# An identity made on GpSimd, one table transfer split in two, and the products of zeros laid anew

**Profiler page.** The page is one execution under the profiler, slowest core; times in us unless marked ns, Lnnn a source line. Parts: engine busy times, 40 slices in busy tenths (PEclk is TensorE's granted clock), DMA queues, the critical chain, the costliest instruction groups (busy, mean ns, idle before and its releaser), DMA issues.

```text
span 143.0 us, 3354 instructions; the slowest of 8 cores (141.6 to 143.0 us)
## 1 busy us (share of the span) xinstructions
PE 129.4 (90%) x1352; PEld 88.1 (62%) x1352; DVE 88.8 (62%) x261; ACT 78.7 (55%) x181; POOL 20.8 (15%) x55
## 2 busy tenths in 40 slices
PE   6999999989877999999889788998996999999890
PEld 2266766947654665679668555785664755456760
DVE  0608999393896875645875776846796961644240
ACT  3235438359615968896939684021814979723150
POOL 8300000002004200202000364000102000134500
PEclk9999999999999999999999999999999999999999
DMA  3999692000000000000000000000000000000000
GB/s 68 200 310 322 208 342 102 5 0 5 2 0 0 5 0 0 5 0 0 0 0 0 5 2 5 0 5 5 0 0 0 0 0 5 0 2 2 0 0 23
DMA packets 2340, 5.81 MB, mean 41 GB/s; under 512 B 507, under 2 KB 1300, under 8 KB 2068
## 3 DMA queue, kind: packets, MB, share of 16 engines
q1 hardware_dynamic: 2324, 5.59, 12.7%
HBM read 5.52 MB, written 0.07 MB: 39 GB/s over the span
## 4 chain that ended last, share of the span: by engine, by line
PE 76%; DVE 13%; ACT 5%; issue 2%; POOL 0%; DVEq 0%; ACTq 0%; POOLq 0%
PE bank L1168 12%; PE bank L1151 9%; PE bank L1340 5%; PE bank L1361 4%; PE bank L1349 4%; PE bank L1163 3%; DVE shift L879 3%; PE bank L1318 3%; PE bank L1172 3%; PE bank L1452 3%; PE bank L1514 3%; PE bank L1231 3%; PE bank L1246 2%; DVE win_probs L928 2%; PE bank L1431 2%
## 5 line engine op out<-in xcount | busy, mean ns | idle before, releaser
L1151 PE MATMUL bank<-zeros 128*128 128x512 bf16 x72 | 22.9, 428 | 1.3 <-POOL zeros L334 1.3
L360 POOL TENSOR_TENSOR X<-X,rows 128x256 f32<-128x256 f32 x6 | 4.4, 726 | 75.3 <-DVE xn L755 75.3
L441 ACT ACTIVATE lnv<-mv,eps 128x2 f32<-128x2 f32 x14 | 4.1, 296 | 20.1 <-DVE mv L750 20.0
L879 DVE TENSOR_REDUCE shift<-bank 128x4 f32<-128x308 f32 x32 | 12.9, 470 | 1.0 <-PE bank L1318 0.9
L1151 PEld LDWEIGHTS bank<-zeros 128*128 128x128 bf16 x72 | 7.4, 112 | 7.9 <-issue 3.7
L1340 PE MATMUL bank<-q_stack,k_stack 100*103 100x256 f32 (+1 forms) x48 | 10.0, 313 | 0.0
L870 DVE SCALAR_TENSOR_TENSOR q_stack<-bank,pack_b,q_stack 32x256 fp32r<-32x256 f32 x16 | 7.1, 477 | 4.5 <-ACT q_stack L512 4.4
L760 DVE TENSOR_TENSOR X<-X,bank 128x256 f32<-128x256 f32 x10 | 4.2, 420 | 8.2 <-PE bank L1172 7.0
L1168 PE MATMUL bank<-xnT_row,pack_b 128*128 128x256 f32 x32 | 7.9, 388 | 1.2 <-ACT xnT_row L454 0.9
L1340 PEld LDWEIGHTS bank<-q_stack,k_stack 100*103 100x103 f32 (+1 forms) x48 | 6.5, 169 | 3.5 <-ACT probs L525 1.5
L525 ACT ACTIVATE probs<-bank,mask_col 103x512 f32<-103x512 f32 (+1 forms) x12 | 7.8, 683 | 1.4 <-PE bank L1340 1.3
(11 more groups left out here) (206 smaller groups left out, 274.9 us busy)
## 6 DMA issues: line engine op xcount, KB each, us to landing
pack_b<-in_pack_b SPq DMA_DIRECT2D x1, 1272.5 KB, 11.3
pack_e<-in_pack_e SPq DMA_DIRECT2D x1, 1038.5 KB, 14.4
pack_a<-in_pack_a SPq DMA_DIRECT2D x1, 709.5 KB, 7.8
pack_c<-in_pack_c SPq DMA_DIRECT2D x1, 514.0 KB, 11.1
pack_d<-in_pack_d SPq DMA_DIRECT2D x1, 481.0 KB, 12.4
pack_a<-in_pack_a SPq DMA_DIRECT2D x1, 400.0 KB, 5.6
pack_m<-in_pack_m SPq DMA_DIRECT2D x1, 328.0 KB, 8.6
X<-in_x SPq DMA_DIRECT2D x2, 128.0 KB, 3.2
```

Source lines behind the costliest of these rows:

```text
L879: dve.tensor_reduce(shift[b][:, c, g, 0:GH], bank[b][g][:, 0:GK].rearrange("p (h k) -> p h k", k=S2), AX.X, ALU.max).then_inc(xa_max[b], 1)
L1151: pe.matmul(target[:, :], zeros[:, 0:P], zeros[:, :], start=True, stop=True)
```

**Starting point.**

| | before |
|---|---|
| time, median of 3 runs | 145.06 us (144.64 to 145.31) |
| profiled execution | 144.75 us, span 143.0 us on its slowest core |
| spans of the 8 cores | 141.6 to 143.0 us, granted clock 0.997 to 1.000 |
| busy, share of the span | PE 90%, PEld 62%, DVE 62%, ACT 55%, POOL 15% |
| products of zeros (L1151) | 72, 22.9 us busy |
| chain of waits, by engine | PE 76%, DVE 13%, ACT 5% |

**Task.**

```python
x = x + _L0_attn_ref(_layernorm(x, axis=-1), ...)    # windowed softmax attention, 16 heads of 8, rotary
x = x + _L0_xattn_ref(_layernorm(x, axis=-1), ctx_1024, ...)
x = x + _L0_ffn_ref(_layernorm(x, axis=-1), ...)     # 128 -> 512 -> 128, gelu
x = x + _L1_attn_ref(_layernorm(x, axis=-1), ...)    # causal linear attention with a gate
x = x + _L1_xattn_ref(_layernorm(x, axis=-1), ctx_1024, ctx_1024, mask_BxS2_bf0, ...)
x = x + _L1_ffn_ref(_layernorm(x, axis=-1), ...)     # base plus an adapter picked by the least reconstruction loss
return x
```

**Modification.** GpSimd makes the identity from a tile of ones with an `affine_select`, and the identity leaves pack a. Cosine and sine are stored by half: the first transfer of pack a has the attention's weights and the small vectors, the second the tables of half 0, the third those of half 1 with the pair mix and `wo`. One semaphore counts GpSimd's constants. The transposes at the start wait for the identity's count and no longer for pack a. The products of zeros are spread over TensorE's order in other numbers and places; the first 14 stay.

```diff
-PACK_A = dict(ident=P, wq=P, wq_sw=P, wk=P, wk_sw=P, wv=KVH * HD, head_mean=P, cos=S, sin=S,
-              mix_d0=P, mix_d1=P, mix=2, wo=P, gain=1, in_group=REP, of_group=NG)
+PACK_A = dict(wq=P, wq_sw=P, wk=P, wk_sw=P, wv=KVH * HD, head_mean=P, gain=1, in_group=REP, of_group=NG,
+              cos0=T, sin0=T, cos1=T, sin1=T, mix_d0=P, mix_d1=P, mix=2, wo=P)
 PACK_B = dict(wq0=NG * P, wk0=NG * SPLIT, wv0=P, wo0=P, wq1=NG * P, wk1=NG * SPLIT, wv1=P, wo1=P, head_of=GH,
...
-        ident = w("a", "ident")
+        ident_all = sb("ident_all", [P, P])
+        ident = ident_all[:, :]
         rows = sb("rows", [P, 4, P])
...
         pack_in = {key: sem(f"pack_{key}_in") for key in packs}
-        tables_in, rows_in, small_in, ctx_in = (sem(n) for n in ("tables_in", "rows_in", "small_in", "ctx_in"))
+        rows_in, small_in, ctx_in = (sem(n) for n in ("rows_in", "small_in", "ctx_in"))
+        tables_in = sems("tables_in")
         SMALL = 16 * 7
...
-        eps_set, ones_set, zeros_set = sem("eps_set"), sem("ones_set"), sem("zeros_set")
-        pad_zero = sem("pad_zero")
+        constants_set = sem("constants_set")
+        ZEROS_SET, EPS_SET, ONE_SET, IDENT_SET, PADS_SET, ONES_SET = 1, 4, 5, 6, 8, 9
         v_room, x_one, shift_set, stack_set = (sems(n) for n in ("v_room", "x_one", "shift_set", "stack_set"))
...
         def _(sp):
-            first = columns(PACK_A)[0]["cos"][0]
-            for b in HALVES:
-                sp.dma_start(X[b][:, :, :], d["x"][T * b:T * (b + 1)].rearrange("(c p) e -> p c e", p=P)).then_inc(x_in[b], 16)
+            first, second = (columns(PACK_A)[0][name][0] for name in ("cos0", "cos1"))
+            sp.dma_start(X[0][:, :, :], d["x"][0:T].rearrange("(c p) e -> p c e", p=P)).then_inc(x_in[0], 16)
+            sp.dma_start(X[1][:, :, :], d["x"][T:2 * T].rearrange("(c p) e -> p c e", p=P)).then_inc(x_in[1], 16)
             sp.dma_start(packs["a"][0][:, 0:first], d["pack_a"][:, 0:first]).then_inc(pack_in["a"], 16)
-            sp.dma_start(packs["a"][0][:, first:], d["pack_a"][:, first:]).then_inc(tables_in, 16)
+            sp.dma_start(packs["a"][0][:, first:second], d["pack_a"][:, first:second]).then_inc(tables_in[0], 16)
+            sp.dma_start(packs["a"][0][:, second:], d["pack_a"][:, second:]).then_inc(tables_in[1], 16)
             sp.dma_start(packs["m"][0][:, :], d["pack_m"]).then_inc(pack_in["m"], 16)
...
         def _(pool):
-            pool.memset(zeros[:, :], 0.0).then_inc(zeros_set, 1)
+            pool.memset(zeros[:, :], 0.0).then_inc(constants_set, 1)
             for i, value in enumerate((1e-5, 1e-6, 4e-5)):
-                pool.memset(eps[:, i:i + 1], value).then_inc(eps_set, 1)
-            pool.memset(xnT_row[:, 0:WIN], 0.0).then_inc(pad_zero, 1)
-            pool.memset(kT_row[:, 0:WIN], 0.0).then_inc(pad_zero, 1)
-            pool.memset(ones[:, :], 1.0).then_inc(ones_set, 1)
-            pool.memset(ones_b[:, :], 1.0).then_inc(ones_set, 1)
+                pool.memset(eps[:, i:i + 1], value).then_inc(constants_set, 1)
+            pool.memset(ones[:, :], 1.0).then_inc(constants_set, 1)
+            pool.wait_ge(constants_set, ONE_SET)
+            pool.affine_select(ident, ones[:, :], [[-1, P]], ALU.is_equal, 0.0, base=0, channel_multiplier=1
+                               ).then_inc(constants_set, 1)
+            pool.memset(xnT_row[:, 0:WIN], 0.0).then_inc(constants_set, 1)
+            pool.memset(kT_row[:, 0:WIN], 0.0).then_inc(constants_set, 1)
+            pool.memset(ones_b[:, :], 1.0).then_inc(constants_set, 1)
             for b in HALVES:
...
                 if (b, ln) == (0, LN_ATT0):
-                    act.wait_ge(eps_set, 3)
+                    act.wait_ge(constants_set, EPS_SET)
                 act.wait_ge(stats_done[b], 2 * NC * (ln + 1))
...
-                return w("a", name)[:, T * b:T * (b + 1)].unsqueeze(1).broadcast_to([P, 2, T])
+                return w("a", f"{name}{b}").unsqueeze(1).broadcast_to([P, 2, T])
...
             def mix_pairs():
-                dve.wait_ge(tables_in, 16)
+                dve.wait_ge(tables_in[1], 16)
                 dve.tensor_scalar(mix_blocks[:, :], w("a", "mix_d0"), w("a", "mix")[:, 0:1], None, ALU.mult
...
             def rotate(b):
-                dve.wait_ge(tables_in, 16)
+                dve.wait_ge(tables_in[b], 16)
                 dve.wait_ge(proj_ps[b], Q0_PS)
...
             def group_gains():
-                dve.wait_ge(tables_in, 16)
+                dve.wait_ge(pack_in["a"], 16)
                 dve.tensor_scalar(gain_group[:, :], w("a", "in_group"), w("a", "gain"), None, ALU.mult).then_inc(gain_set, 1)
...
             def start_warm():
-                pe.wait_ge(zeros_set, 1)
+                pe.wait_ge(constants_set, ZEROS_SET)
                 keep_warm(bank[0][0], WARM_START)
...
                 keep_warm(bank[0][0], 4)
-                pe.wait_ge(pack_in["a"], 16)
+                pe.wait_ge(constants_set, IDENT_SET)
...
             def fold_mix():
-                pe.wait_ge(tables_in, 16)
+                pe.wait_ge(tables_in[1], 16)
                 pe.wait_ge(mix_step, 2)
...
                 else:
-                    pe.wait_ge(pad_zero, 2)
+                    pe.wait_ge(constants_set, PADS_SET)
                 for n in range(NQ):
...
                     pe.wait_ge(mask_set, 1)
-                    pe.wait_ge(ones_set, 2)
+                    pe.wait_ge(constants_set, ONES_SET)
                     pe.wait_ge(pack_in["m"], 16)
...
                 pe.wait_ge(small_in, SMALL)
-                pe.wait_ge(ones_set, 2)
+                pe.wait_ge(constants_set, ONES_SET)
                 pe.wait_ge(x_new[b], ADDED[LN_F1])
...
             transpose_xn(0, LN_ATT0)
-            keep_warm(bank[0][1], 1)
+            keep_warm(bank[0][1], 2)
             transpose_xn(1, LN_ATT0)
...
             project_windows(0)
+            keep_warm(bank[0][0], 1)
             mean_squares(0)
...
             window_shift(0, 0)
+            keep_warm(bank[1][1], 1)
             window_shift(0, 1)
...
             window_shift(0, 3)
-            keep_warm(bank[1][1], 1)
             window_transpose(0, 0)
-            keep_warm(bank[1][0], 3)
             window_transpose(0, 1)
...
             window_shift(1, 0)
-            keep_warm(bank[0][1], 1)
             window_shift(1, 1)
...
             window_transpose(1, 3)
-            keep_warm(bank[0][0], 1)
             transpose_xn(0, LN_X0)
...
             transpose_xn(1, LN_X0)
+            keep_warm(bank[0][1], 1)
             cross_scores(0, 0, 0, FIRST)
-            keep_warm(bank[0][2], 1)
             cross_project(1, 0, FIRST)
...
             cross_scores(1, 0, 0, LAST)
+            keep_warm(bank[0][0], 1)
             cross_output(0, 0)
...
             cross_scores(1, 0, 1, LAST)
-            keep_warm(bank[0][0], 1)
             cross_sums(1, 0, 0)
...
             expert_products()
-            keep_warm(bank[0][0], 2)
+            keep_warm(bank[0][0], 4)
             transpose_xn(0, LN_ATT1)
-            keep_warm(bank[0][1], 1)
             transpose_xn(1, LN_ATT1)
...
             linear_products(0)
-            keep_warm(bank[1][0], 2)
             transpose_keys(1)
             linear_states(1)
-            keep_warm(bank[1][0], 2)
+            keep_warm(bank[1][0], 6)
             linear_values(0, 0)
...
             linear_values(0, 3)
-            keep_warm(bank[0][0], 4)
+            keep_warm(bank[0][0], 2)
             transpose_gated(0)
...
             linear_output(0)
+            keep_warm(bank[0][0], 1)
             linear_values(1, 3)
-            keep_warm(bank[0][0], 2)
+            keep_warm(bank[0][0], 3)
             transpose_gated(1)
             transpose_xn(0, LN_X1)
-            keep_warm(bank[0][1], 2)
+            keep_warm(bank[0][1], 1)
             cross_project(0, 1, FIRST)
...
             linear_output(1)
-            keep_warm(bank[1][0], 4)
+            keep_warm(bank[1][0], 2)
             maxima_scores(0, 1, 1)
-            keep_warm(bank[1][0], 7)
+            keep_warm(bank[1][0], 5)
             transpose_shift(0, 1)
+            keep_warm(bank[0][1], 1)
             transpose_xn(1, LN_X1)
+            keep_warm(bank[0][1], 3)
             cross_project(1, 1, FIRST)
             cross_project(1, 1, LAST)
+            keep_warm(bank[0][1], 1)
             cross_scores(0, 1, 0, FIRST)
...
             maxima_scores(1, 1, 0)
-            keep_warm(bank[0][0], 1)
             cross_scores(0, 1, 1, FIRST)
...
             cross_scores(0, 1, 2, LAST)
+            keep_warm(bank[0][0], 1)
             transpose_shift(1, 1)
...
             cross_output(1, 1)
-            keep_warm(bank[0][0], 1)
+            keep_warm(bank[0][0], 2)
             transpose_xn(0, LN_F1)
-            keep_warm(bank[0][2], 2)
+            keep_warm(bank[0][2], 1)
             encoder_bias(1)
             encoders(0)
+            keep_warm(bank[0][0], 1)
             transpose_xn(1, LN_F1)
```

(6 more changed lines are left out.)

**Outcome.** Change in run time: -0.56%.

The changed kernel takes 144.48 us (median of 19 runs) against 145.14 us of the kernel before in the same session. The ratio is 0.9944 with a 95% interval of 0.9922 to 0.9966, so 0.8 us are gained (0.5 to 1.1). The profiled execution of the changed kernel took 142.83 us and is the fastest of its 19, and the slowest core of the one before had a late last store (told at the end), so the two traces show a larger gain than the medians.

What follows compares the result with a forecast made beforehand. TensorE was taken to set the pace at the start and ScalarE to end the window stage; -0.3 + 0.2 - 0.6 - 0.3 + 0.5 = -0.5 us gave 144.5 us, range 143.6 to 145.4.

Steps and rivals of the forecast that it cites:

- The wait on the transfer: At the start, the first transposes load at 7.38 us, released by pack a's transfer; the change takes that wait away.
- The size of that term: At the start, zeros end at about 7.1 us, so only some 0.3 us of 0.82 us idle loading can be won.
- The transfers: Pack a's split tables at the start: they win nothing, as no wait at the start ends on them.
- The other zeros: Products of zeros behind the start: each on the chain is worth 0.21 us; terms +0.2, -0.6, -0.3, +0.5 us.
- a zero removed between the shifts of half 1: Ahead of the window stage, in TensorE's order: its removal gives 0.2 us.
- the one added ahead of the mean squares: A product of zeros added to TensorE's order ahead of the mean squares: it costs 0.21 us.
- the three zeros between the window transposes: Window stage: taking them out wins little, as ScalarE copies to 24.67 us and window products start at 24.78.
- The zero removed ahead of the next transposes: One product of zeros ahead of the transposes at 33.57 us: its removal gives 0.2 us.
- the one between the transposes of the second attention: One product of zeros removed between the second attention's transposes: it gives 0.2 us.
- the two taken out later: Two of the four zeros at 92.05 us: removal gives about 0.3 us, because VectorE's result comes soon after.
- those ahead of and inside the second cross attention: Products of zeros added before the second cross attention and inside it: they cost about 0.5 us.
- The rival: Around 22 us TensorE idles, its clock falls, some 4 us of window products take twice as long: 148.5 us; slower 0.13.

**Why the prediction was right, and which step was too small.**

The forecast was 144.5 us, and 144.48 us was measured; the ratio of 0.9944 (0.9922 to 0.9966) is a gain of 0.8 us where 0.5 us was summed. The forecast's range, 143.6 to 145.4 us, also held the time of the kernel before, so what became of its terms says more than the number.

The main cause is the wait that was taken away: the transposes of half 0 no longer stand behind pack a's transfer, and the first projection starts at 7.56 us in the mean of the cores in place of 8.47. A kernel in which only that was changed (the identity from GpSimd, transfers and zeros as before) brought it to 8.07 us, and the median span of the cores at a granted clock of 0.99 or more, over all executions, from 141.9 to 141.35 us. The whole new start, with the zeros as before, brought it to 7.88 and 7.70 us in two profiled executions and the median span to 141.2 and 141.0 us, as low as the changed kernel's 141.2, and left the time behind the projection as it was (131.02 to 131.18 us against 131.09 to 131.16).

**The wait on the transfer, named rightly.** The forecast took the first transposes to be released by pack a and the wait to be what goes. With only that wait put back into the changed kernel, the transposes loaded 0.06 us behind the transfer's landing on six of the eight cores, the first projection returned to 8.37 us in the mean, and the median span rose from 141.2 to 141.55 us. Most of the cores of that profiled execution also had late zeros, so the size rests more on the identity alone.

**The size of that term, the step that failed.** The forecast let the first 14 zeros end at 7.1 us and so allowed the start 0.3 us. It had read this from one core, where the last zero loads at 6.41 us (by the 6.08 us that the 14 take from 1.32 us on, their end there is 7.40 us). That core is one where all zeros run 0.43 us apart. With the whole new start and the old zeros six of 16 cores were such, and their projection stood at 8.11 to 8.18 us; against 8.34 us in the mean of four such cores before, that is a gain of 0.2 us. On the others the pace rose earlier: the transposes loaded between 5.5 and 6.5 us, and the projection, now behind half 1's layer norm or the transfer, started at 7.13 to 7.86 us. The trace of before had shown it on three of its other cores; on one of them the zeros' loads ended at 5.5 us and the transposes then waited 1.86 us. The term measured 0.91 us in the profiled execution and 0.59 and 0.77 us in the two with the old zeros, each with the transfer's share (next paragraph) in it. That the zeros were the limit where the gain stayed small was shown by taking four of the 14 out of the changed kernel: the transposes then loaded at 5.50 to 5.57 us and the projection started at 7.54 to 7.84 us on every core, and the median span was 140.9 us.

**The transfers, put at nothing and worth a part of the gain.** The forecast said that the split tables win nothing. For what stands behind the first projection nothing speaks against it: with the whole new start that time was as before. But without the identity the first transfer of pack a is also shorter, 340.5 KB in place of 400, and the projection needs it. It landed at 7.15 us in the mean of 40 cores in place of 7.47 us (24 cores). With the wait put back, so that the transposes again stood behind it, the median span was still 0.35 us under that of before, while the zeros laid anew gave nothing in that median. On top of the identity alone the new transfers are worth 0.15 and 0.35 us (141.35 us to 141.2 and 141.0), with medians that are sure to 0.1 or 0.2 us. The forecast had no term for this. Whether the shorter first transfer or the split behind it brings the earlier landing is not shown, as a kernel with the tables alone split was not run.

**The other zeros, near in their sum by luck and wrong in their parts.** The forecast gave them a gain of 0.2 us, as 0.9 us of gains less 0.7 us of costs. Behind the first projection the changed kernel takes 130.99 us against 131.13, and the zeros alone in the kernel before made it 131.00 to 131.04 us, so they are worth 0.1 us. Their ratio alone, 0.9994 (0.9955 to 1.0033), does not exclude more. By the same stretches on one core (core 7), between additions to x:

| stretch | before | after |
|---|---|---|
| first projection to the first addition | 22.90 us | 22.80 us |
| third to fourth addition (first cross attention) | 7.43 us | 7.22 us |
| sixth to seventh (linear attention) | 25.16 us | 25.34 us |
| all others together | 75.65 us | 75.61 us |

In the first stretch 0.2 us had been expected from a zero removed between the shifts of half 1, and 0.2 us back from the one added ahead of the mean squares. On core 6, counted from the first projection, the added one put the mean squares 0.16 us later and what follows them 0.06 us, and the removed one gave nothing. The gain came at the three zeros between the window transposes, which had been called worth little because ScalarE was busy to its end: the window products start 0.28 us earlier. The chain of waits of the kernel before ran through these zeros, and the one after runs through ScalarE at that place (core 6, before and then after):

```profile
21.81 0.65 PE bank L1151 x3
```

```profile
19.72 1.46 ACT win_exp L481 x3
```

By these chains TensorE's order ended that stage before, and ScalarE ends it now; 0.11 us of the 0.28 are left at the next scores and at the first addition.

The zero removed ahead of the next transposes gave 0.02 us, the one between the transposes of the second attention nothing (from the addition to the projections 2.81 us before and after on core 6). In the first cross attention 0.21 us came unforecast; the one change to TensorE's order there is a zero moved from among the scores to ahead of an output product, and so into the stretch ahead, which did not grow (13.09 and 13.08 us). In the linear attention the values start 0.30 us later behind the six zeros (core 6, counted from the addition before), a cost that the forecast did not name, and the two taken out later give about 0.1 us in place of 0.3. None of these zeros was tried by itself. The 0.5 us set down as the cost of those ahead of and inside the second cross attention were not there: its stretches kept 8.06, 16.36 and 4.23 us, so these zeros seem to lie in waits.

**The rival did not come.** The granted clock stayed at 0.999 to 1.000 on all cores, and the window products were not slower (1.16 us before and after).

**What to carry to other kernels.**

Where several cores run one program, read a wait on all of them before sizing it: the slowest core's loads waited 0.8 us for the transfer, those of three neighbours 1.8 to 2.0 us. A thing made on an idle engine in 0.29 us can stand in for a piece of a large transfer, and what is won is mainly the wait of the work that needed only that piece, and less the bytes. Filler in front of a wait is free only while it ends before the wait would; when the wait goes, the filler is the next limit.

**What the runs showed of the hardware that was not expected.**

The pace of the same 14 products at the start differs between the cores of one execution. In the changed kernel's profile 7 to 12 of them loaded at the slow pace of 0.43 us, in other executions up to all 14; three at the later pace take 0.65 us. That is 512 columns at 1.2 and at 2.4 GHz, while the granted clock in the profile's rows reads 1.00 from 1 to 8 us, at both paces. That reading says nothing of the first microseconds: the trace's first record of the clock starts at 4.0 us on core 6, where the pace rises, and at 4.0 to 7.4 us on the other cores that have one. The spacing of the loads is what shows the pace there. The Trainium skill, on the page "TensorE: Matmul & The Clock Gate", section "Wait — 56ns, not 53.3ns?", gives 426.7 and 215.7 ns from start to start for 512 columns, and the section "What's actually happening" says that the number of slow products differs from run to run (6, 11 or 14 in its example); the traces here agree with both.

The last store, 64 KB, usually lands 1.5 to 1.6 us after its issue. On core 6 of the kernel before it took 2.7 us, and that alone made this core the slowest; SyncE's waits there, and on core 7:

```profile
SPq L94 <- DMA out<-x_own: 2.4, 1, 2.4
```

```profile
SPq L94 <- DMA out<-x_own: 1.2, 1, 1.2
```

Such a late store (2.7 to 3.3 us) was seen on one core in five of the eight profiled executions. In the metric of the slowest core it adds 1.1 to 1.7 us, more than the whole gain of the change.
